# The products of a blocked convolution, each split into two of 64 stationary columns

## The diff under test

Each product of the convolution becomes two: one with the first 64 columns of the stationary data block, which writes partitions 0 to 63 of `ps_conv`, and one with the last 64, which writes partitions 64 to 127. Both move the same weights. The products stand in the order first half, second half, for each group and then for each pair. The signal stays on the very last one. Nothing else is changed.

```diff
+                sides = [slice(0, P // 2), slice(P // 2, P)]
                 for g in range(GROUPS):
-                    mm(ps_conv[:, g * P:(g + 1) * P], x[:, g, :], conv_w[:, g, :], start=(g == 0), stop=False,
-                       skip_group_check=True)
+                    for side in sides:
+                        mm(ps_conv[side, g * P:(g + 1) * P], x[:, g, side], conv_w[:, g, :], start=(g == 0), stop=False,
+                           skip_group_check=True)
 
                 for pair in range(PAIRS):
-                    out = ps_conv[:, 2 * pair * P:2 * (pair + 1) * P].rearrange("p (g x) -> p g x", g=2)
-                    last = mm(out[:, :, P // 2:], x[:, GROUPS + pair, :],
-                              conv_w[:, GROUPS + pair, :].rearrange("p (g x) -> p g x", g=2),
-                              start=False, stop=True, skip_group_check=True)
+                    for side in sides:
+                        out = ps_conv[side, 2 * pair * P:2 * (pair + 1) * P].rearrange("p (g x) -> p g x", g=2)
+                        last = mm(out[:, :, P // 2:], x[:, GROUPS + pair, side],
+                                  conv_w[:, GROUPS + pair, :].rearrange("p (g x) -> p g x", g=2),
+                                  start=False, stop=True, skip_group_check=True)
                 last.then_inc(s["conv"], 1)
```

## The computation

```
x = x + L0_ffn(L0_cond(x))      # L0_cond: grouped convolution, 9 taps, 4 groups of 8 channels,
                                #          plus a bias of sample and channel
x = x + L1_ffn(L1_cond(x))      # L1_cond: a 32x32 matrix of each sample over the channels

out = lax.conv_general_dilated(x, weight, window_strides=(1,), padding=[(4, 4)],
                               dimension_numbers=('NCH', 'OIH', 'NCH'), feature_group_count=4)

base = xf @ W_base.T + b_base                     # 512 -> 512
lora = sum over the top 2 of 8 experts of rank 16
out  = base + lora
```

## Where the time went without the edit

| | before |
|---|---|
| time, median of 2 runs | 381.52 us (381.44 to 381.6) |
| the profiled execution's span | 379.7 us |
| TensorE matmuls busy | 369.9 us, 97% |
| TensorE weight loads busy | 361.5 us, 95% |
| VectorE, ScalarE, GpSimd busy | 54%, 33%, 46% |
| chain that ended last | TensorE 94%, DMA 4% |
| mean granted TensorE clock | 0.991 |

### Its profile

One profiled execution on the slowest core, in us unless ns is written; L12 is line 12 of the kernel. 1 busy time (PEld: TensorE's weight loads), 2 busy tenths in 40 slices (PEclk: granted clock), 3 DMA queues, 4 the chain that ended last, 5 costly groups with the idle time before them and its releaser, 6 DMA issues.

```text
span 379.7 us, 8431 instructions
## 1 busy us (share of the span) xinstructions
PE 369.9 (97%) x2649; PEld 361.5 (95%) x2649; DVE 205.7 (54%) x834; ACT 125.3 (33%) x372; POOL 173.2 (46%) x144
## 2 busy tenths in 40 slices
PE   7969999999999999999999999999999999999996
PEld 5569999999999999999999999999999999999995
DVE  3547655556455555645555554555555454555545
ACT  2544333233233323323332332333233233223331
POOL 5247643543453454355345435534543553454450
PEclk9969999999999999999999999999999999999999
DMA  8938445443434434343453434344333434433101
GB/s 270 390 131 228 146 125 154 128 125 116 146 124 124 152 124 117 123 147 124 124 152 124 115 120 148 127 124 151 125 120 115 143 128 129 150 126 110 55 29 56
DMA packets 41051, 51.91 MB, mean 137 GB/s; under 512 B 7184, under 2 KB 23344, under 8 KB 41040
## 3 DMA queue, kind: packets, MB, share of 16 engines
q1 hardware_dynamic: 40368, 51.26, 42.4%
q10 hardware_dynamic: 672, 0.52, 0.4%
HBM read 34.70 MB, written 17.06 MB: 136 GB/s over the span
## 4 chain that ended last, share of the span: by engine, by line
PE 94%; DMA 4%; DVE 1%; ACT 0%; issue 0%; SPq 0%; DVEq 0%; ACTq 0%
PE ps_out L425 36%; PE ps_out L439 24%; PE ps_out L462 12%; PE ps_conv L378 8%; PE ps_mix L476 8%; PE ps_conv L383 4%; DMA y_scratch<-y 2%; DMA x_first<-in_x_phase 1%; PE ps_t L448 1%; PE ps_out L448 1%; DVE y_first L909 0%; ACT mix_nat L598 0%; DVE y_first L895 0%; DVE y L895 0%; PE ps_t L523 0%
## 5 line engine op out<-in xcount | busy, mean ns | idle before, releaser
L425 PE MATMUL ps_out<-wa,yT 128*128 128x392 f32 x756 | 154.7, 352 | 0.0
L425 PEld LDWEIGHTS ps_out<-wa,yT 128*128 128x128 f32 x756 | 130.8, 189 | 1.9
L439 PE MATMUL ps_out<-wb,yT 128*128 128x256 f32 x756 | 103.0, 286 | 0.0
L439 PEld LDWEIGHTS ps_out<-wb,yT 128*128 128x128 f32 x756 | 94.4, 189 | 0.0
L1006 POOL TENSOR_TENSOR yT<-y_raw,yT 128x512 fp32r<-128x512 f32 x31 | 40.0, 1292 | 95.6 <-ACT yT L598 95.6
L1017 POOL TENSOR_TENSOR base_bias<-passed,bias 128x512 f32<-128x512 f32 x31 | 40.0, 1291 | 91.5 <-ACT passed L649 91.5
L462 PE MATMUL ps_out<-lb_w,hwT 128*128 128x256 f32 x384 | 57.2, 285 | 4.1 <-ACT hwT L598 4.1
L462 PEld LDWEIGHTS ps_out<-lb_w,hwT 128*128 128x128 f32 x384 | 52.6, 190 | 4.8 <-issue 4.1
L1012 POOL TENSOR_TENSOR xb<-x_tok,bias 128x512 f32<-128x512 f32 x32 | 41.7, 1303 | 3.2 <-DMA bias<-in_bias 3.2
L598 ACT ACTIVATE hwT<-ps_t 128x128 fp32r<-128x128 f32 x34 | 9.5, 278 | 101.8 <-PE ps_t L448 101.8
L833 DVE MAX8 top<-ps_out 128x8 f32<-128x8 f32 x64 | 10.9, 170 | 57.9 <-issue 56.6
(11 more groups left out here) (101 smaller groups left out, 341.0 us busy)
## 6 DMA issues: line engine op xcount, KB each, us to landing
x_raw<-in_x_phase SPq DMA_DIRECT2D x30, 384.0 KB, 3.1
x_tok<-in_x_tok SPq DMA_DIRECT2D x32, 256.0 KB, 2.6
out<-res SPq DMA_DIRECT2D x31, 256.0 KB, 2.0
y_scratch<-y SPq DMA_DIRECT2D x30, 256.0 KB, 2.2
y_raw<-y_scratch SPq DMA_DIRECT2D x30, 256.0 KB, 2.6
wa_raw<-in_wa SPq DMA_DIRECT2D x2, 784.0 KB, 8.4
wb_raw<-in_wb SPq DMA_DIRECT2D x2, 512.0 KB, 8.5
x_first<-in_x_phase SPq DMA_DIRECT2D x2, 384.0 KB, 6.8
```

Of the source, the lines that this page charges most:

```text
L425: last = mm(out_banks(y, t)[:, 0, 0:AR + DH], features(y, t, dp)[:, k, :], wa[y][:, wp, k, :], start=(n == 0 and k == 0), stop=(n == len(S ...
L439: last = mm(out_banks(y, t)[:, 1, OUT], features(y, t, dp)[:, k, :], wb[y][:, wp, k, :], start=(n == 0 and k == 0), stop=False, skip_group ...
```

## Expected

TensorE was taken to bound the kernel; two edges of about 0.165 us and a 0.11 us stagger, together 0.44 us a tile over 32 tiles, 14 us, give 381.5 + 14 = 395.6 us. Range 384 to 429 us.

## On the chip

Slower: a run takes 2.5% more time than it did.

| | before | after |
|---|---|---|
| time, median of 2 runs | 381.52 us | 391.15 us (390.73 to 391.58) |
| ratio to before | | 1.0249 (95% interval 1.0229 to 1.0269): slower |
| span of the profiled execution | 379.7 us | 389.8 us (that execution's time: 391.58 us) |
| records of matmuls | 2649 | 3033 |
| weight loads busy | 361.5 us | 362.0 us |

The medians differ by 9.6 us and the profiled spans by 10.1: both profiled executions had a mean clock of 0.991, and the changed kernel's other one, with 0.995, took 390.73 us. The chain of waits over one tile of the changed kernel (start, length, what) answers to the earlier trace rows.

A forecast was written before the change was run, and what follows sets the result against it.

The forecast's parts named there:

- The likeliest case: In the convolution's stretch: halves run side by side, still 1.34 us, plus 0.44 us a tile, 14 us; 396 us.
- That 64 stationary columns make no matmul cheaper: In the convolution: streaming sets a matmul's 112 ns, so 64 stationary columns don't shorten it and halved loads gain nothing.
- The price of the changes: At each edge between full and half array the pipeline empties: about 0.165 us, twice a tile.
- The stagger of 0.11 us a tile: In the convolution: both first-half passes stand ahead of the second's, costing one slot more, 0.11 us a tile.
- The serial case: In the convolution: halves run one after the other, 12 slots added a tile, 43 us; 424 us, a third chance.

## Afterwards

### Why the prediction was right, and where a term of it was not

The prediction said 396 us, slower; the kernel took 391.15 us. Point by point:

- **What costs the time: right.** The likeliest case was that the two halves run side by side and that the added time is paid where TensorE goes from a full array to a half one and back. Shown: with the second half's matmuls left out the kernel still took 392.3 us; with only a third of the narrow matmuls kept but the same two changes of shape a tile it took 392.0 us; with four changes a tile instead of two, and 16 narrow matmuls a tile instead of 24, it took 402.4 us, against 381.8 us without any. The added time goes with the number of changes, 10.2 us for two and 20.5 for four, and not with the number of narrow matmuls. This is the main cause: two changes of array shape a tile cost 0.32 us together, in 32 tiles 10.2 us (the profiled spans differ by 10.1 us).
- **That 64 stationary columns make no matmul cheaper: right but for 2%.** Twelve narrow matmuls alone on half of the array took 1.46 us a tile with the change to the half array, the same as 24 in pairs. In the records one of them starts every 0.109 us, where a wide one did every 0.112; that gives back 0.03 us a tile, about 1 us in all.
- **The price of the changes, put at 0.165 us each: near in sum by luck, wrong in its parts.** The forecast took each change as one emptied pipeline, a matmul's record less the spacing to the next: 0.33 us a tile, 10.6 us in all. The chain of waits shows 0.32, but 0.12 of it in the convolution's own stretch and 0.20 in the product behind it. The records show two delays at each change. First, the weight load is not issued ahead of its matmul: the first narrow matmul starts 0.21 us after the last wide one, where neighbours were 0.12 apart, and where the kernel with four changes a tile comes back to wide matmuls of 128 moving columns, the first starts 0.21 us after the last narrow pair, in place of 0.11. That is about 0.10 us each way. Second, the load of the next matmul, otherwise hidden behind the matmul ahead, now stands open: the second narrow slot comes after 0.16 us and not 0.11, and in the same kernel with four changes the second wide matmul comes after 0.21 us and not 0.11. So the first delay was put too high (0.33 us a tile for about 0.19) and the open loads, 0.05 and 0.10 us, were left out; the two errors nearly cancel. That the array has to empty in the first delay fits these figures but is not seen, as the profile models the ends of matmuls. The open load costs twice as much where it has twice the columns; that the columns are the reason was not tested by itself.
- **The stagger of 0.11 us a tile, 3.5 us in all: this term was wrong, and it is most of the miss.** It had the second half start one slot late, as both matmuls of the first half's product stand ahead of it in the program. In the trace the two halves start 0.007 us apart from the first matmul on. With all twelve matmuls of the first half ahead in the program, the second half began as soon as three were left waiting, so the two that stand ahead in the changed kernel hold up nothing.
- **The serial case, the halves one after the other, 424 us at a third of the chance: did not come.** It comes near when the program sets the halves apart: all of one half's products ahead of the other's took 419.5 us.

The Trainium skill, TensorEngine Tiling (Array Packing), Key Properties, says that changing the tiling mode drains TensorE, while tiles of one mode take loads and matmuls in parallel. The runs agree as far as they show it: 0.32 us for a change in and a change back, nothing for the second half.

The other engines had no part: between 100 and 300 us TensorE's matmuls wait for no other engine in either kernel, and the mean granted clock was 0.991 in both profiled executions.

### What to carry to other kernels

Splitting a stationary operand over column halves buys next to nothing where it already fills all columns: here, in plain fp32 with 128 moving columns, a pair costs 0.109 us and one wide matmul 0.112. Each stretch of narrow matmuls inside a stream of wide ones pays for going in and coming back, here 0.32 us for a stretch of twelve slots and 0.34 for one of four, so narrow products should stand together or not be made. Products of different halves should alternate in the program; with all of one half ahead, only four of twelve slots were shared.

### What the runs showed of the hardware

- Matmuls on different column halves start out of program order. With all of the first half's matmuls ahead of all of the second's, three matmuls of the first half, due before the second half's first (159.74 us), started at 159.84, 159.95 and 160.06 us. The Trainium skill, TensorE: Matmul & The Clock Gate, Part 3, The mechanism, has matmuls start and end strictly in program order; here the measurement decides, and for starts on two halves it differs. In these runs the matmul with the signal, the last narrow one of the program, was also the last of them to start (160.99 us in the same kernel). Whether a signal on the last instruction is safe where its half runs ahead of the other was not tried.
- In that kernel the second half started only when three of the first half's twelve matmuls were left waiting, not earlier, and so in every tile of the loop. What limits the engine's reach ahead is open.
- A first weight load that finds no matmul of its own half ahead stands open even without a change of shape: in the kernel with all of the first half ahead of all of the second, the second half's first matmul has a record of 0.32 us and the next starts 0.16 us later, the rest 0.27 and 0.11. This separates the open load (0.05 us for 64 columns) from the rest of what a change of shape costs.
